# Reordering one slot of an attention pipeline: VectorE's chain, TensorE's transposes, and the copies of ScalarE

### What is the reference?

```python
q = _ln(_fp8_linear_pertensor(ln_out, wq, ...).reshape(b, s, g, hpg, d), qln_w, qln_b)
k = _ln(_fp8_linear_pertensor(ln_out, wk, ...).reshape(b, s, g, d), kln_w, kln_b)
v = _fp8_linear_pertensor(ln_out, wv, ...).reshape(b, s, g, d)
core = _gqa(q, k, v)                       # softmax(q k^T / sqrt(d)) v
...                                        # the same with qx and the context's kx, vx: xout
cat = jnp.concatenate([core, xout], axis=-1)
catq = _div_clamp_fp8(cat, proj_smooth)    # divide, clip to +-448, round to fp8
x = x + jnp.einsum('bsi,oi->bso', catq, wproj) * (proj_in_scale * proj_w_scale)
x = x + ffn(layernorm(x))                  # 8 experts, 2 for each row
```

### What was edited?

VectorE's slot: the maximum of the scores, the heads' multiply and the sum of squares come first, the normalisation of q and k after the variance. The reciprocal of the softmax sums moves from the end of the slot to the start of the next one, and so does GpSimd's multiplication of the probabilities with it, which now stands ahead of its power. The factors (`sfac`) get a second buffer. The sum of the output projection into `h_all` moves from the end of slot 7 to the start of the next slot 0. The next sequence's statistics move behind the mask and magic of slot 0 and its layer norm to slot 1; one of the rounding operations (`xs`) moves from slot 5 to slot 7, and the core inputs' rounding stands ahead of `catq`. TensorE's slot: the output projection and the heads come ahead of the transposes of q and k, which are last. ScalarE's slot: v is copied ahead of q and k, and the parts of the input division stand ahead of the evacuation of q and k.

```diff
-R_SUM, R_STAT, ... = 7, 0, ...
-X_STAT, X_T, X_QUANT, X_CORE, X_CROSS = 0, 1, 5, 7, 1
+R_SUM, R_STAT, ... = 0, 0, ...
+X_STAT, X_NORM, X_T, X_QUANT, X_CORE, X_CROSS = 0, 1, 1, 5, 7, 1
-        sfac = sb("sfac", [P, NL])
+        sfac = sb("sfac", [P, 2, NL])
...
 # TensorE: slot
 #   scores, projection, transposes of pp as before; then
+                k = u - L_OUT
+                ...   (ps_y, moved up unchanged)
+                k = u - L_HEAD
+                ...   (ps_o, moved up unchanged)
                 k = u - L_QKT
                 ...
-                k = u - L_OUT
-                ...
-                k = u - L_HEAD
-                ...
 # ScalarE: slot
                     nc.scalar.activation(sq[:, :], ps_qkv[:, 0:LW], ACT.Square).then_inc(s.squared, 1)
+                    need(act, s.heads, b, u - NU + 1)
+                    nc.scalar.activation(vv[:, u, :], ps_kv[:, KW:2 * KW], ACT.Copy)
                     need(act, s.normed, b, u - 1)
-                    nc.scalar.activation(raw[:, u % 2, :], ps_qkv[:, 0:LW], ACT.Copy)
-                    need(act, s.heads, b, u - NU + 1)
-                    nc.scalar.activation(vv[:, u, :], ps_kv[:, KW:2 * KW], ACT.Copy).then_inc(s.copied, 1)
+                    nc.scalar.activation(raw[:, u % 2, :], ps_qkv[:, 0:LW], ACT.Copy).then_inc(s.copied, 1)
...
+                if u in X_PARTS and has(b + 1):
+                    input_divided(b + 1, *X_PARTS[u])     # was behind the evacuation of q and k
 # VectorE: slot
-                if u == X_STAT and has(b + 1):
-                    input_statistics(b + 1)
-                if live(b, k):
-                    ...   (qn<-raw,sfac, first in the slot)
+                if u == R_SUM and has(b - 2):
+                    need(dve, s.attn, b, -NU)
+                    ...   (h_all<-ps_y,psc,h_all, was near the end of slot 7)
+                if live(b, kr):                            # kr = u - L_PT
+                    need(dve, s.exped, b, kr + 1)
+                    need(dve, s.probs, b, kr - 1)
+                    nc.vector.reciprocal(rinv[:, kr % 2, :], esum[:, kr % 2, :]).then_inc(s.inverted, 1)
                 ...   (nmax<-ps_s, yb<-ps_o,rsm, ssum<-sq, clip of yb, svar)
+                if live(b, k):
+                    need(dve, s.fac, b, k + 1)
+                    need(dve, s.qkT_ps, b, k - 1)
+                    ...   (qn<-raw,sfac[:, k % 2, :])
+                ...   (row<-h_all for routing, moved behind it)
+                if u == X_NORM and has(b + 1):
+                    input_normalised(b + 1)
                 ...   (mask, xq for cross, magic)
+                if has(b + 1):
+                    if u == X_STAT:
+                        input_statistics(b + 1)
+                    if u == X_QUANT:
+                        input_rounded(b + 1)
+                    if u == X_CORE:
+                        input_shifted(b + 1)
                 ...   (ya)
-                if live(b, ks):
-                    ...   (rinv for ks = u - L_SCORE)
+                if u == X_CORE and has(b + 1):
+                    input_quantised(b + 1, True)
+                if u == R_STAT and has(b - 2):
+                    statistics(b - 1)
+                if u == R_TOP and has(b - 2):
+                    choice(b)                              # was ahead of ya
                 ...   (catq)
 # GpSimd: slot
+                k = u - L_PT
+                ...   (pp<-pp,rinv first; was L_SCORE, behind the power)
                 k = u - L_NORM
                     need(pool, s.var, b, k + 1)
-                    need(pool, s.normed, b, k)
-                    nc.gpsimd.tensor_tensor(sfac[:, :], svar[:, :], neghalf[:, :], ALU.pow).then_inc(s.fac, 1)
+                    need(pool, s.normed, b, k - 1)
+                    nc.gpsimd.tensor_tensor(sfac[:, k % 2, :], svar[:, :], neghalf[:, :], ALU.pow).then_inc(s.fac, 1)
```

More of the change, by code:

```diff
@@ L19 @@
 CORE, CROSS = 0, 1
-R_SUM, R_STAT, R_T, R_LOGIT, R_TOP, R_RANK, R_PLACE, R_SEND0, R_SEND1 = 7, 0, 2, 3, 4, 5, 6, 6, 7
-X_STAT, X_T, X_QUANT, X_CORE, X_CROSS = 0, 1, 5, 7, 1
+R_SUM, R_STAT, R_T, R_LOGIT, R_TOP, R_RANK, R_PLACE, R_SEND0, R_SEND1 = 0, 0, 2, 3, 4, 5, 6, 6, 7
+X_STAT, X_NORM, X_T, X_QUANT, X_CORE, X_CROSS = 0, 1, 1, 5, 7, 1
 X_PARTS = {2: (0, 3), 3: (3, 6), 4: (6, 8)}
@@ L376, in slot @@
                     last.then_inc(s.pT_ps, 1)
-                k = u - L_QKT
-                if live(b, k):
[L380 to L395, removed]
                 k = u - L_OUT
@@ L421, in slot @@
                     last.then_inc(s.heads, 1)
+                k = u - L_QKT
+                if live(b, k):
+                    need(pe, s.normed, b, k + 1)
+                    need(pe, s.qkT_ok, b, k)
+                    if u == X_T + 1 and has(b + 1):
+                        need_b(pe, s.tT_ok, b, 2)
+                    routing(b, u)
+                    if u == X_T and has(b + 1):
+                        input_transposed(b + 1)
+                    for j in range(NL):
+                        dst = ps_qT[:, j * P:(j + 1) * P] if j < UH else ps_kT[:, (j - UH) * P:(j - UH + 1) * P]
+                        last = nc.tensor.transpose(dst, qn[:, k % 2, j * P:(j + 1) * P], ident[:, :])
+                    last.then_inc(s.qkT_ps, 1)
+                else:
+                    routing(b, u)
+                    if (b, u) == (0, X_T):
+                        need_b(pe, s.tT_ok, 0, 1)
+                        input_transposed(1)
             pe.wait_ge(s.c_in, 32)
@@ L554, in slot @@
                                          scale=col(o + 2)).then_inc(s.qkT_ok, 1)
[L555 to L559, removed]
+                if u == X_T and has(b + 1):
+                    input_evacuated(b + 1)
                 routing(b, u)
@@ L706, in input_rounded, with input_shifted @@
                 nc.vector.tensor_scalar(xm[:, :, :], xm[:, :, :], FP8_TINY, 24.0, ALU.max, ALU.mult).then_inc(s.xmagic, 1)
+            def input_shifted(bx):
                 need_b(dve, s.xmagic, bx, 1)
@@ L719, in slot @@
             def slot(b, u):
-                ko, ks, kv, k = u - L_QUANT, u - L_SCORE, u - L_NORM, u - L_QKT
+                ko, kr, ks, kv, k = u - L_QUANT, u - L_PT, u - L_SCORE, u - L_NORM, u - L_QKT
                 kind = CROSS if kv % NU >= HALF else CORE
-                if u == X_STAT and has(b + 1):
-                    input_statistics(b + 1)
[L725 to L730, removed]
+                if u == R_SUM and has(b - 2):
+                    need(dve, s.attn, b, -NU)
+                    h = h_all[:, b - 2, :]
+                    nc.vector.scalar_tensor_tensor(out=h, in0=ps_y[:, 0:H], scalar=psc[:, :], in1=h,
+                                                   op0=ALU.mult, op1=ALU.add).then_inc(s.h_ok, 1)
+                if live(b, kr):
+                    need(dve, s.exped, b, kr + 1)
+                    need(dve, s.probs, b, kr - 1)
+                    nc.vector.reciprocal(rinv[:, kr % 2, :], esum[:, kr % 2, :]).then_inc(s.inverted, 1)
                 if live(b, ks):
@@ L740, in slot @@
                                             rsm[:, h:h + UH].unsqueeze(2).to_broadcast([P, UH, P]), ALU.mult).then_inc(s.y_ok, 1)
[L741 to L747, removed]
                 if live(b, kv):
@@ L759, in slot @@
                                                    op0=ALU.mult, op1=ALU.add).then_inc(s.var, 1)
+                if live(b, k):
+                    need(dve, s.fac, b, k + 1)
+                    need(dve, s.qkT_ps, b, k - 1)
+                    nc.vector.tensor_tensor(qn[:, k % 2, :].rearrange("p (h d) -> p h d", d=D),
+                                            raw[:, k % 2, :].rearrange("p (h d) -> p h d", d=D),
+                                            sfac[:, k % 2, :].unsqueeze(2).to_broadcast([P, NL, D]), ALU.mult).then_inc(s.normed, 1)
+                if u == R_T and has(b - 2):
+                    need_b(dve, s.h_fac, b, -1)
+                    need_b(dve, s.sent0, b, -2, 16)
+                    need_b(dve, s.x2_copied, b, -2)
+                    need_b(dve, s.x2T_ps, b, -2)
+                    nc.vector.tensor_scalar(row[:, 0, 0:H], h_all[:, b - 2, :], hmv[:, 0:1], hr[:, 1:2], ALU.subtract,
+                                            ALU.mult).then_inc(s.x2_ok, 1)
+                if u == X_NORM and has(b + 1):
+                    input_normalised(b + 1)
                 if live(b, ko):
@@ L769, in slot @@
                     nc.vector.tensor_scalar(ym[:, :], ym[:, :], FP8_TINY, 24.0, ALU.max, ALU.mult).then_inc(s.magic, 1)
-                if u == R_TOP and has(b - 2):
-                    choice(b)
+                if has(b + 1):
[5 more added lines that the diff above has]
+                        input_shifted(b + 1)
                 if live(b, ko):
@@ L774, in slot @@
                     nc.vector.tensor_tensor(ya[:, :], yb[:, :], ym[:, :], ALU.add).then_inc(s.added, 1)
-                if live(b, ks):
-                    need(dve, s.exped, b, ks + 1)
```

(19 more changed lines are left out.)

### What did one profiled run look like?

How to read it: one execution, slowest core, us unless ns; L and a number is a source line. 1 busy time by engine, 2 the same in 40 slices (tenths; PEclk the granted TensorE clock), 3 DMA queues, 4 the chain that set the end, 5 groups by cost and what they waited for, 6 DMA issues and landing times. The chain is left out here.

```text
span 1157.2 us, 23413 instructions
## 1 busy us (share of the span) xinstructions
PE 970.2 (84%) x6578; PEld 730.4 (63%) x6579; DVE 967.5 (84%) x2330; ACT 827.3 (71%) x2284; POOL 492.5 (43%) x467
## 2 busy tenths in 40 slices
PE   1578899999898999989898999989987439999990
PEld 0346677777677777767676777767755316666660
DVE  6999999999999999999999999999999924344334
ACT  4788887979797887979797887979887414444440
POOL 3653444454545444454545444554526202222220
PEclk9689999999999999999999999999998859999996
DMA  9400110000000000000000000000034221111117
GB/s 358 198 1 2 52 68 10 6 10 5 14 0 14 5 9 9 5 9 5 14 0 14 5 9 9 5 9 5 10 113 152 82 74 51 60 58 56 58 38 227
DMA packets 25577, 52.84 MB, mean 46 GB/s; under 512 B 3408, under 2 KB 19024, under 8 KB 23344
## 3 DMA queue, kind: packets, MB, share of 16 engines
q1 hardware_dynamic: 19696, 40.38, 10.1%
q0 software_dynamic: 3408, 9.34, 2.2%
q10 hardware_dynamic: 2432, 2.63, 0.7%
HBM read 40.90 MB, written 13.42 MB: 47 GB/s over the span
## 5 line engine op out<-in xcount | busy, mean ns | idle before, releaser
L911 POOL TENSOR_TENSOR sfac<-svar,neghalf 128x6 f32<-128x6 f32 x128 | 175.7, 1373 | 363.9 <-DVE svar L758 321.8
L526 ACT ACTIVATE pp<-ps_s,nmax 128x128 f32<-128x128 f32 x512 | 185.7, 405 | 130.3 <-DVE nmax L734 130.2
L356 PE MATMUL ps_qkv<-w_parts,xq 128*128 128x512 f16 (+1 forms) x1024 | 196.3, 337 | 70.8 <-DVE xq L715 23.6
L356 PEld LDWEIGHTS ps_qkv<-w_parts,xq 128*128 128x128 bf16 x1024 | 96.8, 100 | 139.7 <-issue 40.3
L728 DVE TENSOR_TENSOR work<-work,sfac 128x768 f32<-128x768 f32 x128 | 164.0, 1282 | 0.6
L921 POOL TENSOR_TENSOR pp<-pp,rinv 128x512 f32<-128x512 f32 x128 | 153.7, 1201 | 22.3 <-DVE rinv L778 22.1
L338 PEld LDWEIGHTS ps_s<-qkT 128*128 128x128 f32 x1024 | 135.2, 193 | 8.7 <-issue 2.3
L407 PE MATMUL ps_y<-wp_parts,catq 128*128 128x256 f16 x1024 | 134.4, 275 | 3.9 <-DVE catq L782 3.9
L338 PE MATMUL ps_s<-qkT 128*128 128x128 f32 x1024 | 136.1, 276 | 1.4 <-ACT pp L526 1.4
L419 PE MATMUL ps_o<-pT,vv 128*128 128x256 f32 x512 | 133.3, 383 | 1.3 <-DVE yb L739 1.3
L526 ACT ACTIVATION_READ_ACCUMULATOR pp<-ps_s,nmax 128x1 f32 x512 | 122.5, 243 | 0.0
(11 more groups left out here) (170 smaller groups left out, 2076.5 us busy)
## 6 DMA issues: line engine op xcount, KB each, us to landing
w_raw<-in_wup SPq DMA_DIRECT2D x8, 1024.0 KB, 4.9
w_parts<-in_wunit SPq DMA_DIRECT2D x7, 1024.0 KB, 10.6
t_xg<-rows SPq DMA_DIRECT2D x39, 129.0 KB, 2.0
t_yy<-ybuf SPq DMA_DIRECT2D x16, 256.0 KB, 4.1
wp_parts<-in_wpunit SPq DMA_DIRECT2D x7, 512.0 KB, 16.5
ctx_raw<-in_ctxT SPq DMA_DIRECT2D x16, 128.0 KB, 2.1
wp_raw<-in_wdown SPq DMA_DIRECT2D x4, 512.0 KB, 4.8
w_raw<-in_wdown SPq DMA_DIRECT2D x4, 512.0 KB, 3.8
```

The lines of the kernel that those rows point to most:

```text
L356: last = nc.tensor.matmul(dst, xq[:, version, c, :], wt[:, u, c, lo:lo + w], start=(c == 0 and half == 0), stop=(c == KC - 1 and half == 1))
L526: last = nc.scalar.activation(pp[:, k % 2, j, :], ps_s[:, j * P:(j + 1) * P], ACT.Exp, bias=nmax[:, k % 2, j:j + 1], scale=1.0, accum_out= ...
L911: nc.gpsimd.tensor_tensor(sfac[:, :], svar[:, :], neghalf[:, :], ALU.pow).then_inc(s.fac, 1)
```

### What were the times without the change?

| | |
|---|---|
| median of 3 runs | 1156.89 us (1149.36 to 1160.77) |
| the profiled execution, its time | 1159.01 us |
| its span in the profile | 1157.2 us |
| TensorE (PE) busy in the span | 970.2 us, 84% |
| VectorE (DVE) busy | 967.5 us, 84% |
| ScalarE (ACT) busy | 827.3 us, 71% |
| GpSimd (POOL) busy | 492.5 us, 43% |
| DVE, PE and ACT busy between 400 and 680 us | 265.61, 255.09 and 230.12 of 280 us |

### What was predicted before the run?

VectorE was taken to bound the kernel; losing 2.8 and 1.5 us a sequence, it yields to TensorE at about 49.7 us for 52. Over some 15 sequences that saves 34 of 1157 us: 1123 us, range 1100 to 1150.

### Did it help?

The edit saved 4.1% of the run time.

The changed kernel takes 1107.45 us (median of 4 runs, 1105.43 to 1110.85) against 1155.85 us for the kernel before, run on the same chip: a ratio of 0.9585 with a 95% interval of 0.9559 to 0.9611, 48.4 us less. The profiled execution has a span of 1106.4 us, against 1157.2 us.

A forecast was written before the change was run, and what follows sets the result against it.

The forecast's parts named there:

- VectorE sets the pace, TensorE takes over: In one sequence's eight slots: VectorE, busy 49.5 of 52 us, falls to about 47.7; TensorE, busy 47.7, then sets the end.
- The normalisation loses 2.8 us a sequence: VectorE's normalisation, no longer beside GpSimd's multiply of the probabilities, saves 8 x 0.35 = 2.8 us a sequence.
- the sum: Forecast for one sequence: TensorE's 47.7 us busy plus its remaining waits, about 49.7 us in place of 52.
- The layer norm's wait of 1.5 us goes, and counts: VectorE's wait before the layer norm, for GpSimd's factor, goes: 1.5 us a sequence less for VectorE.
- TensorE still waits 1.7 us for the rounded inputs, of which the sum takes a part, and 0.1 us a slot for the normalisation: TensorE keeps part of its 1.7 us a sequence for rounded inputs, and perhaps 0.1 us a slot before the transposes.
- 2.3 us over 15 sequences make 34 us: Whole kernel: 2.3 us saved in each of some 15 sequences, 34 us of 1157, the experts staying as they are.
- The strongest way to the other side: Late normalisation delays TensorE's last transposes, maximum waits for scores: 0.4 us more a slot, about 1170 us; slower by over 1%: 0.06.
- the prediction's second term: The layer norm's wait for GpSimd's factor on VectorE, taken to fall by 1.5 us a sequence.

### Why was the prediction right, and where its terms were mis-sized?

The main cause of the 48.4 us is that VectorE's instructions no longer come second to GpSimd's multiply of the probabilities. Two runs show it. The changed kernel with the normalisation back at the front of VectorE's slot takes 1106.2 us; with GpSimd's multiply and the reciprocal that releases it also put back to their old moment, and nothing else, it took 1139.3 us, 33 us more. In that kernel the normalisation took 1.59 us in the mean, against 0.95 us, and VectorE was busy for 49.5 us a sequence, against 46.3 us, and 49.7 us in the kernel before. And with the multiply narrowed to 8 of 128 columns and the order left as it was, the kernel took 1097.6 us in place of 1156.8; that run also shortens GpSimd's own work.

- **VectorE sets the pace, TensorE takes over.** Right. VectorE was busy 49.7 of 52.2 us a sequence and is busy 45.8 of 49.2 us; TensorE, idle for 4.3 us before, is idle for 2.4 us.
- **The normalisation loses 2.8 us a sequence.** Right: 1313 to 949 ns, eight times, is 2.9 us. The sum left out three other instructions that paid beside the same multiply. Once a sequence each in the loop, the wide rounding of the inputs fell from 1.49 to 0.55 us, the mask from 1.15 to 0.43 and the places from 1.04 to 0.16: 2.5 us. It also left out what the multiply costs at its new moment, which comes late in some slots: the clip takes 1.6 us a sequence more and the last subtraction (`catq`) 0.3 us. VectorE's busy time fell by 3.95 us, not 2.8.
- **The layer norm's wait of 1.5 us goes, and counts.** The wait went. Moved alone, in the old order, it brought nothing: the kernel took 1154.4 us, and TensorE was seen to wait up to 2.1 us for the layer norm. Beside the other moves it may well count, as said at the end.
- **TensorE still waits 1.7 us for the rounded inputs, of which the sum takes a part, and 0.1 us a slot for the normalisation.** Wrong in kind, near in size: the sum, 49.7 us with TensorE busy for 47.7, leaves 2.0 us for both, and 2.4 us are there. But all of it stands before the transposes of the probabilities, for a multiply that GpSimd starts late because it sends the routing rows first. TensorE's busy time by the profile also fell by 1.1 us, to 46.8; why is open. So the sequence takes 49.2, not 49.7 us.
- **2.3 us over 15 sequences make 34 us.** This was too small in both of its parts. A sequence gained 3.0 us in the loop, 0.5 us by the step above and 0.2 us because the old period is 52.2 us from layer norm to layer norm, where the sum took 52.0. Seen at the layer norm of each next sequence, twelve periods from 152.68 to 777.94 us became twelve from 143.58 to 734.17 us: 34.7 us, where the sum had 27.6. The other 18.0 of the 52.7 us that the experts start earlier lie before and behind them, where the sum had three sequences at 2.3 us. There VectorE also prepares weights and was more crowded still: the period in which it rounds the output weights took 57.65 us with VectorE busy for 55.47, and takes 48.87 with 48.02. At the end its rounding of the experts' weights fell from a mean of 2.92 to 2.28 us. The experts' stage, counted from VectorE's first instruction in it, is about 2 us longer (212.2 to 214.1 us), which makes 50.8 us of span.
- **The strongest way to the other side**, the late normalisation holding up TensorE in every slot, is real but was closed by the change itself: with TensorE's old order the changed kernel took 1217.6 us in a single run, slower than before.
- **The maximum ahead of the normalisation**, which looks like the point of the reordering, brings nothing by itself: with the normalisation back ahead of it the kernel took 1106.2 us.

What stays open: the kernel with the multiply at its old moment is still 16 us faster than the kernel before. VectorE is as busy in it, but idle for only 1.1 us a sequence in place of 2.5, a difference about as large as the layer norm's old wait of 1.5 us. That fits the prediction's second term, but which of the other moves brings it (the layer norm together with TensorE's order, the rounding of the inputs ahead of `catq`, ScalarE's copies) was not taken apart.

### What carries over to other kernels?

When one instruction has two durations in a trace (0.96 and 1.79 us here, for the same shape), look at what GpSimd started just before it: the difference is a wait that the profile counts as busy time. Where GpSimd has time to spare, schedule its large element-wise work beside VectorE's reductions and PSUM reads, or so that it starts second. Try it first by making GpSimd's instruction short, which prices the whole effect in one run; as GpSimd's own work goes with it, a reordering may bring less (48 us here, against 59). Moving one engine's operation late in its slot needs the consumer's order moved with it, or a ring closes through both.

### What did the runs show of the hardware?

GpSimd's multiply and some of VectorE's instructions hold each other up almost entirely, and the one that starts second pays. The normalisation took 1.79 us when the multiply started 0.06 to 0.21 us earlier, and the multiply 1.66 us when the normalisation started 0.16 us earlier. Even the operation on 8 columns rose from 0.16 to 1.04 us, and the clip, with one input, from 0.28 to 1.10 us. The reductions (0.69 and 0.94 us) and the heads' multiply with an operand in PSUM (0.68 us) kept their time beside it. The Trainium skill, page "SBUF — State Buffer", section "Who interferes with whom", says that VectorE and GpSimd share a pair of ports, that an instruction of VectorE with two SBUF inputs (against one of GpSimd that reads SBUF) or in a two-port mode contends for it, and that whoever issues first holds it while the other fully blocks. By that rule the trace agrees for the multiply, in both orders.

When the two start within a few hundredths of a microsecond, the order of the recorded starts does not tell who pays. The kernel before:

```profile
455.69 1.49 DVE L715 TENSOR_TENSOR xq<-xs,xm 128x768 bf16<-128x768 bf16 x1
```

```profile
455.72 1.03 POOL L921 TENSOR_TENSOR pp<-pp,rinv 128x512 f32<-128x512 f32 x1
```

The rounding is recorded 0.03 us ahead and still pays, 1.49 in place of 0.55 us. The multiply is not the only instruction of GpSimd with this effect: at 470.55 us in the kernel before it starts a subtraction of 128x256 numbers for the context (0.79 us), and the normalisation that starts 0.18 us later takes 1.43 in place of 0.96 us.

GpSimd's power on 6 columns, which lasts 1.36 us, behaves otherwise. The timeline of the kernel before:

```profile
492.55 1.35 POOL L911 TENSOR_TENSOR sfac<-svar,neghalf 128x6 f32<-128x6 f32 x1 [3.23 <-ACT pp L526]
...
492.76 0.29 DVE L769 TENSOR_SCALAR ym<-ym 128x512 bf16<-128x512 bf16 x1
...
493.08 0.42 DVE L774 TENSOR_TENSOR ya<-yb,ym 128x512 bf16<-128x512 bf16 x1
```

Both VectorE instructions, one of them with two SBUF inputs, start and end within the power and keep their 0.29 and 0.42 us. The same page and section have the first comer hold the pair for its whole instruction; these rows differ, and the measurement decides: the power keeps VectorE out for no time that can be seen. It is itself held up when the normalisation starts just before it (by 0.15 us at 523.17 us in the changed kernel), to a mean of 1.99 us in the changed kernel from 1.37 us. With the normalisation back ahead of the maximum it takes 1.37 us again, and the kernel 1106.2 us in place of 1107.5, so this costs the kernel nothing that can be seen.
